# Four heads side by side in the product with v, denominators from summed probabilities

## The edit

Blocks now hold one key tile of four heads. Each head's product with v is 32 columns wide, and four heads fill one bank; groups of four heads alternate between the two ring banks. GpSimd adds the probabilities of key tiles 0 and 1, and of 2 and 3, head by head; products of 32 columns of ones with these sums gather the denominators of four heads in a PSUM bank of their own (for the last group tiles 2 and 3 go in unadded). VectorE inverts that bank in four quarters and multiplies. Scores have five banks, which the small products (`t2`, `mt`) share; 12 tiles of probabilities are held where 8 were; ScalarE's copies and VectorE's transposes of the denominators go.

```diff
-SLOTS = 8
-BANKS = 6
+SLOTS = 12
+BANKS = 5
+DEN = 5
...
-PV_STEP = {2 * i + 2: i for i in range(H // 2 - 1)}
-OUT_STEP = {HT * (g + 1) + 1: g for g in range(KT - 1)}
+NORMAL_STEP = {HT * g + 6: g for g in range(KT - 1)}
+OUT_STEP = {HT * g + 7: g for g in range(KT - 1)}
...
 def block_probs(b):
-    return [(2 * (b // 2) + c, 2 * (b % 2) + k) for k in range(2) for c in range(2)]
+    return [(HT * (b // HT) + j, b % HT) for j in range(HT)]
...
-        v = sb("v", [P, TT, HP, 3 * HD])
-        probs = sb("probs", [P, SLOTS, S])
+        v = sb("v", [P, TT, D])
+        probs = sb("probs", [P, 8, S])
...
+        def prob(h, k):
+            i = slot(h, k)
+            return first_probs[:, i, :] if i < HT else probs[:, i - HT, :]
...
-            def divide(g):
-                pool.wait_ge(den_set, g + 1)
-                pool.wait_ge(o_copied, HT * (g + 1))
-                nc.gpsimd.tensor_tensor(osb[:, g, :], osb[:, g, :], den_inv, ALU.mult).then_inc(o_set, 1)
+            def add_probs(g, part):
+                if part:
+                    pool.wait_ge(sum_read, 2 * g + 1)
...
+                for j in range(HT):
+                    h, k = HT * g + j, 2 * part
+                    pool.wait_ge(*bank_read("probs", h, k))
+                    pool.wait_ge(*bank_read("probs", h, k + 1))
+                    nc.gpsimd.tensor_tensor(prob_sum[:, j, :], prob(h, k), prob(h, k + 1), ALU.add).then_inc(sum_done, 1)
...
             negated_maxima(0)
             negated_maxima(1)
-            for g in range(2, KT):
-                negated_maxima(g)
-                divide(g - 2)
-            divide(KT - 2)
+            add_probs(0, 0)
+            negated_maxima(2)
+            add_probs(0, 1)
+            add_probs(1, 0)
+            negated_maxima(3)
+            add_probs(1, 1)
+            add_probs(2, 0)
+            add_probs(2, 1)
+            add_probs(3, 0)
...
                 for h, k in block_probs(b):
-                    at = 2 * HD * (h % 2)
-                    mm = nc.tensor.matmul(ring[0][at:at + 2 * HD, :], v[:, k, i, HD * (h % 2):HD * (h % 2 + 2)], probs[:, slot(h, k), :], start=(k == 0), stop=(k == TT - 1))
+                    at = HD * (h % HT)
+                    mm = nc.tensor.matmul(ring[g % 2][at:at + HD, :], v[:, k, HD * h:HD * (h + 1)], prob(h, k), start=(k == 0), stop=(k == TT - 1))
                 mm.then_inc(pv_done, 1)
+            def sum_keys(g, source, first, last):
+                if first and g:
+                    pe.wait_ge(den_set, 4 * g)
+                for j in range(HT):
+                    mm = nc.tensor.matmul(bank[DEN][HD * j:HD * (j + 1), :], ones[:, 0:HD], source(j), start=first, stop=last)
+                return mm
+            def summed_probs(g, part, last):
+                pe.wait_ge(sum_done, HT * (2 * g + part + 1))
+                sum_keys(g, lambda j: prob_sum[:, j, :], part == 0, last).then_inc(sum_read, 1)
...
                 if b:
                     probs_v(b - 1)
+                if b % HT == 3:
+                    summed_probs(b // HT, 0, False)
+                if b % HT == 1 and b > 1:
+                    summed_probs(b // HT - 1, 1, True)
...
+            sum_keys(KT - 1, lambda j: prob(H - HT + j, 2), False, False).then_inc(sum_read, 1)
             probs_v(H - 1)
+            sum_keys(KT - 1, lambda j: prob(H - HT + j, 3), False, True).then_inc(den_part, 1)
...
             for b in range(H):
-                if b >= 2:
-                    act.wait_ge(pv_done, b - 1)
-                for h, k in block_probs(b):
+                if b >= 3:
+                    act.wait_ge(pv_done, b - 2)
+                for j, (h, k) in enumerate(block_probs(b)):
+                    if b >= 3:
+                        act.wait_ge(sum_done, HT * ((b - 3) // 2) + j + 1)
                     exponentials(h, k)
-                if b in PV_STEP:
-                    copy_pv(PV_STEP[b])
...
-            def turn_sums(i):
...
-            def invert_sums(g):
...
+            def invert_sums(g, q):
+                if q == 0:
+                    dve.wait_ge(*((sum_read, 2 * g + 2) if g < KT - 1 else (den_part, 1)))
+                nc.vector.reciprocal(den_inv[:, q * P:(q + 1) * P], bank[DEN][:, q * P:(q + 1) * P]).then_inc(den_set, 1)
+            def divide(g):
+                dve.wait_ge(den_set, 4 * (g + 1))
+                dve.wait_ge(pv_done, HT * (g + 1))
+                nc.vector.tensor_tensor(osb[:, g, :], ring[g % 2][:, :], den_inv, ALU.mult).then_inc(o_set, 1)
...
             for b in range(H):
-                if b + LEAD < H:
-                    for t in range(TT):
+                for t in range(TT):
+                    if b + LEAD < H:
                         head_max(b + LEAD, t)
-                if b in PV_STEP:
-                    turn_sums(PV_STEP[b])
-                    if PV_STEP[b] % 2:
-                        invert_sums(PV_STEP[b] // 2)
+                    if b in NORMAL_STEP:
+                        invert_sums(NORMAL_STEP[b], t)
+                if b in NORMAL_STEP:
+                    divide(NORMAL_STEP[b])
```

More of the change, by code:

```diff
@@ L66, in ring_uses @@
     uses = [("proj", m, r, c) for m, r in PAIRS_KQ for c in range(2)]
[L67 to L71, removed]
+    return uses + [("v", t) for t in range(TT)]
 def within_step(h):
@@ L100, in ring_turns @@
     for i, use in enumerate(ring_uses()):
-        k = i % 2 if use[0] == "proj" else 0 if use[0] == "v" else 1
+        k = i % 2
         at[use] = (k, count[k])
@@ L116, in block_probs @@
 def block_probs(b):
-    return [(2 * (b // 2) + c, 2 * (b % 2) + k) for k in range(2) for c in range(2)]
+    return [(HT * (b // HT) + j, b % HT) for j in range(HT)]
 def bank_uses():
-    uses = [("max", h, t) for h in range(LEAD) for t in range(TT)]
+    uses = []
+    for kind, *which in AFTER_QK:
+        if kind == "max":
+            uses += [("max", which[0], 2 * which[1] + i) for i in range(2)]
+        elif kind != "v":
+            uses.append((kind, *which))
     for b in range(H):
@@ L128, in bank_uses @@
                 uses.append(("max", b + LEAD, t))
+        uses += within_step(b)
+        uses += after_step(b)
     return uses
@@ L147, in slot @@
 def slot(h, k):
-    b = 2 * (h // 2) + k // 2
-    return (4 * b + block_probs(b).index((h, k))) % SLOTS
+    return (HT * (HT * (h // HT) + k) + h % HT) % SLOTS
 GU = turns([(u, f) for f in range(FT) for u in "gu"], 4)
@@ L188, in block_kernel @@
         mrow = sb("mrow", [P, 2, S], F16)
-        rden = sb("rden", [P, S // HD])
         y32 = sb("y32", [P, 2, S])
-        den_turned, den_inv = y32[:, 0, :], y32[:, 1, :]
+        den_inv = y32[:, 1, :]
+        first_probs = qhl[:, :, :, :, :].rearrange("p i c a s -> p (i c a s)").bitcast(F32).rearrange("p (n s) -> p n s", n=HT)
+        prob_sum = qb[:, :, :, :].rearrange("p i c s -> p (i c) s")
         gact, hf = qb[:, 0, :, :], qb[:, 1, :, :]
@@ L217, in block_kernel @@
         wp = probs_flat.rearrange("p (k n) -> p k n", k=KT)
-        above = v[:, :, :, :].rearrange("p t i c -> p (t i c)")[:, 0:KT * D].bitcast(F16).rearrange("p (k n) -> p k n", k=KT)
+        above = v[:, :, :].rearrange("p t d -> p (t d)").bitcast(F16).rearrange("p (k n) -> p k n", k=KT)
         below = osb[:, :, :].rearrange("p t d -> p (t d)").bitcast(F16).rearrange("p (k n) -> p k n", k=KT)
@@ L230, in block_kernel @@
         x2_squares = osb[:, :, :]
-        ux = v[:, :, :, :].rearrange("p t i c -> p (t i c)")[:, 0:KT * D].bitcast(F16).rearrange("p (q k s) -> p q k s", q=2, k=KT)
+        ux = v[:, :, :].rearrange("p t d -> p (t d)").bitcast(F16).rearrange("p (q k s) -> p q k s", q=2, k=KT)
         inv_all = rope[:, 0, :]
@@ L258, in block_kernel @@
         nm_step, nm_set, mrow_in = sem("nm_step"), sem("nm_set"), sems("mrow_in", KT)
-        pv_done, o_copied, den_turn, den_inverse, den_set, o_set = (sem(s) for s in ("pv_done", "o_copied", "den_turn", "den_inverse", "den_set", "o_set"))
+        pv_done, sum_done, sum_read, den_part, den_set, o_set = (sem(s) for s in ("pv_done", "sum_done", "sum_read", "den_part", "den_set", "o_set"))
         ot_hi, ot_lo = sem("ot_hi"), sem("ot_lo")
@@ L333, in maxima @@
             def maxima(g):
-                sp.wait_ge(*ring_read("mt", g))
+                sp.wait_ge(*bank_read("mt", g))
                 sp.dma_start(qS[96:128, g * HT:(g + 1) * HT, :],
@@ L346, in _ @@
             maxima(3)
-            sp.wait_ge(*ring_read("t2", 2 * KT))
+            sp.wait_ge(*bank_read("t2", 2 * KT))
             load_group(0)
@@ L352, in _ @@
             sp.wait_ge(pick_in, 16)
-            sp.wait_ge(pv_done, H)
+            sp.wait_ge(sum_read, 2 * KT)
             load_group(2)
@@ L375, in _ @@
             inverse(0)
-            pool.wait_ge(emb_done, 1)
-            nc.gpsimd.memset(v[:, :, :, HD:2 * HD], 1.0).then_inc(memory_set, 1)
             inverse(1)
@@ L384, in negated_maxima @@
```

(97 more changed lines are left out.)

## The program it belongs to

```python
x = x_norm_modulated(x, cond)                      # first block, quantised projection of cond
nx = ada_rmsnorm(x, time_emb, ...)                 # S = 512 tokens, D = 512
q, k, v = (nx @ w + b for each of wq, wk, wv)      # H = 16 heads of HD = 32; rotary on q and k
probs = softmax(q @ k.T / sqrt(HD))                # per head, 512 x 512
attn = (probs @ v).reshape(b, s, D)
x = x + attn @ wo + bo
nx = ada_rmsnorm(x, time_emb, ...)
return x + gelu(nx @ w_gate) * (nx @ w_up) @ w_down
```

## Baseline

| | |
|---|---|
| median of 3 runs | 309.55 us (309.3 to 311.4) |
| profiled execution, its own time | 307.04 us |
| its span (slowest core; 302.6 to 304.9 on the eight) | 304.8 us |
| TensorE busy | 275.5 us, 90% |
| VectorE busy | 181.5 us, 60% |
| ScalarE busy | 142.5 us, 47% |
| GpSimd busy | 12.4 us, 4% |

### Profiler output for the unedited kernel

One profiled execution on the slowest core, in us unless ns is written; L12 is line 12 of the kernel. 1 busy time (PEld: TensorE's weight loads), 2 busy tenths in 40 slices (PEclk: granted clock), 3 DMA queues, 4 the chain that ended last, 5 costly groups with the idle time before them and its releaser, 6 DMA issues.

```text
span 304.8 us, 3806 instructions; the slowest of 8 cores (302.6 to 304.9 us)
## 1 busy us (share of the span) xinstructions
PE 275.5 (90%) x1420; PEld 134.5 (44%) x1420; DVE 181.5 (60%) x284; ACT 142.5 (47%) x226; POOL 12.4 (4%) x26
## 2 busy tenths in 40 slices
PE   0379959999999998999998898999999999999995
PEld 0279933446445443222323453444444444444442
DVE  0195979897999578862427769973525343431113
ACT  1624756543416475768877715651515151421110
POOL 0002100000000002010100020000000000000000
PEclk9999999998799999999999899999999999999999
DMA  3999998199920050004904132196000000000003
GB/s 103 340 342 337 333 312 249 34 121 121 121 32 9 19 206 0 19 0 117 313 3 156 52 110 97 25 335 260 4 1 0 0 2 0 0 2 0 0 0 138
DMA packets 8272, 32.86 MB, mean 108 GB/s; under 512 B 1184, under 2 KB 4896, under 8 KB 6176
## 3 DMA queue, kind: packets, MB, share of 16 engines
q1 hardware_dynamic: 8256, 32.64, 38.0%
HBM read 27.92 MB, written 1.05 MB: 95 GB/s over the span
## 4 chain that ended last, share of the span: by engine, by line
PE 72%; DVE 11%; DMA 7%; ACT 5%; issue 2%; SPq 2%; POOL 0%; DVEq 0%; ACTq 0%; POOLq 0%
PE ring L417 19%; PE pair L652 13%; PE pair L417 12%; PE ring L539 9%; DVE mx L1071 4%; DMA mods_w<-in_t 4%; PE pair L425 3%; PE pair L509 3%; PE pair L507 3%; DMA attn_area<-qhl 2%; PE pair L549 2%; PE pair L609 2%; PE pair L458 2%; PE ring L609 2%; ACT osb L798 1%
## 5 line engine op out<-in xcount | busy, mean ns | idle before, releaser
L1071 DVE TENSOR_REDUCE mx<-pair 128x1 f32<-128x512 f32 x64 | 39.4, 682 | 7.5 <-PE pair L507 7.2
L652 PE MATMUL pair<-hT,attn_area 128*128 128x512 f16 x192 | 43.6, 379 | 0.0
L417 PE MATMUL pair<-nx,attn_area 128*128 128x512 f16 x168 | 38.1, 379 | 1.0 <-DVE nx L1017 0.5
L417 PE MATMUL ring<-nx,attn_area 128*128 128x512 f16 x168 | 37.4, 379 | 0.0
L791 ACT ACTIVATE probs<-pair 128x512 f32<-128x512 f32 x64 | 33.1, 603 | 2.8 <-PE pair L509 2.5
L539 PE MATMUL ring<-probs,v 128*64 128x512 f32 x128 | 31.0, 604 | 2.1 <-ACT osb L798 2.0
L652 PEld LDWEIGHTS pair<-hT,attn_area 128*128 128x128 f16 x192 | 18.8, 98 | 22.7
L417 PE MATMUL ring<-nx,wqkvo 128*128 128x512 f16 x96 | 24.0, 416 | 3.3 <-DVE nx L1015 3.1
L417 PEld LDWEIGHTS pair<-nx,attn_area 128*128 128x128 f16 x168 | 16.0, 98 | 22.0 <-DVE nx L1017 2.9
L872 ACT CAST hT<-qb 128x512 f16<-128x512 f32 x16 | 9.9, 618 | 33.4 <-DVE qb L1223 32.0
L417 PEld LDWEIGHTS ring<-nx,attn_area 128*128 128x128 f16 x168 | 16.4, 98 | 19.8
(11 more groups left out here) (141 smaller groups left out, 349.7 us busy)
## 6 DMA issues: line engine op xcount, KB each, us to landing
mods_w<-in_gud SPq DMA_DIRECT2D x4, 1536.0 KB, 9.2
mods_w<-in_t SPq DMA_DIRECT2D x1, 3072.0 KB, 15.1
attn_area<-qhl SPq DMA_DIRECT2D x24, 128.0 KB, 6.9
stage<-in_gud SPq DMA_DIRECT2D x2, 1536.0 KB, 7.7
probs<-in_gud SPq DMA_DIRECT2D x2, 1536.0 KB, 8.2
probs<-in_w_proj SPq DMA_DIRECT2D x4, 512.0 KB, 9.2
mods_w<-in_t SPq DMA_DIRECT2D x1, 2048.0 KB, 19.1
attn_area<-in_wqkvo SPq DMA_DIRECT2D x2, 1024.0 KB, 23.8
```

Of the source, the lines that this page charges most:

```text
L417: mm = nc.tensor.matmul(ps, lhs(p, k), rhs(q, k), start=(k == 0 and p + q == 0), stop=(k == KT - 1 and (p, q) == PARTS[-1]))
L652: mm = nc.tensor.matmul(bank[m], wdn[:, f // GF % 4, p, f % GF, m * P:(m + 1) * P], hT[:, q, f % 3, :], start=(f == 0 and p + q == 0), sto ...
L1071: nc.vector.tensor_reduce(mx[:, h, t:t + 1], bank[n], AX_X, ALU.max).then_inc(bank_free[n], 1)
```

## Expected

TensorE was taken to set the pace in the attention steps. Early steps 4.9 us saved and 6.3 lost, late steps and tail 2.1 saved: net about 1 us, 308.5 us, range 303.5 to 313.5.

## Timing with the edit

Run time went up by 3.9%.

The changed kernel takes 321.69 us (median of 6 runs, 321.0 to 323.69), the kernel before 309.88 us beside it. The ratio is 1.0391, 95% interval 1.0356 to 1.0425: slower by 3.9%, where no change was forecast (308.5 us, 303.5 to 313.5).

The account below looks back on a forecast made before the run.

Parts of the forecast that it names:

- the forecast for the late steps: From step 9, four parts of GpSimd's adds in a row, 20 us, set the pace: 25.5 us until the last sums, against 29.7.
- Four heads side by side halve the product with v: On TensorE, a block of the product with v takes 0.97 us instead of 1.94; sixteen blocks make 15.5 us, before 31.0.
- The products of ones: On TensorE, nine sets of ones products for the denominators add 8.7 us; after them TensorE still saves 6.8 us.
- The wait for late adds costs step 5 about 1.8 us: GpSimd's adds, 1.27 us each, gate the exponentials; the one after the third group of maxima starts late, costing about 1.8 us.
- The forecast's own slower case: Waits don't overlap as reckoned: late steps win nothing, step 9 held up as step 5; about 314 us; chance of slower 0.27.
- The first group's inversions hold up step 7 by 4.5 us: VectorE's first group of inversions, 4.4 us, falls among step 6's maxima and holds step 7 up by about 4.5 us.
- the tail grows by 2.1: From the last product with v to the output's low half: 4.8 us becomes 6.9 us.
- the steps up to the last score product of step 8: The forecast's early steps: 4.9 us saved and 6.3 us lost.

## Afterwards

### Why the prediction was wrong

The main cause of the measured slowdown is the place of the adds in GpSimd's program. They stand behind the negation of the maxima, which must wait for the last head's maxima in step 8 (of steps 0 to 15). GpSimd idled 9.9 us, then at 137.9 us started adds that could have started at 133.9, when their inputs were there and their buffer was free. ScalarE's exponentials waited for the slots that the adds read, and TensorE, at the products of ones with the sums (which give the denominators), for 4.07 us at a stretch in step 9; for the same reason step 5 took 1.7 us longer than it had to. With only those calls reordered, the ratio to the kernel before fell from 1.039 to 1.008: 3.1 of the 3.9 points.

The step that failed is the forecast for the late steps: that from step 9 the adds in a row set the pace and TensorE's work fits inside their time. The steps of the argument, on core 0 (its span grew from 303.2 to 314.6 us):

- *Four heads side by side halve the product with v.* It held: a block of it (four probability tiles) takes 1.06 us where 0.97 was estimated and where two heads at a time took 1.94, and the product as a whole went from 31.0 to 17.9 us. The Trainium skill, "TensorEngine Tiling (Array Packing)", section Theoretical Speedup, gives up to 4 times for 32 columns and up to 2 for 64; the trace agrees in the step from the one to the other, 1.94 to 1.06. With the new way to the denominators taken out the kernel ran at 0.963 of the time before; as it then makes no denominators at all, this bounds what the quarters can win. The products of ones cost 10.2 us where 8.7 were forecast, some records of both at the low clock, so that TensorE was spared 2.9 us in place of 6.8; with the adds moved, at the full clock, it was 4.5.
- *The wait for late adds costs step 5 about 1.8 us.* It held for that step: with the adds ahead it was 1.7 us shorter (5.6 us to 3.9 from one block to the next). The late adds also cost 2.0 us in the three steps behind, for which the forecast had nothing: 0.6 at the products of ones that read these sums, the rest in records at the low clock.
- *From step 9 four parts of adds in a row set the pace, 25.5 us to the last sums against 29.7 before.* This step failed, and with it the forecast. From the last score product of step 8 to the end of the last sums 33.9 us went by (135.9 to 169.8 us); read in the same way, it was 30.1 before. Only the first part of the adds is waited for; it stretched the way from the ninth block of the product with v to the tenth from 3.2 us to 9.0. Behind it the adds set no pace: with a second buffer they no longer waited for the products of ones, and the steps took the same time (21.0 us from the tenth block to the last, 21.2 with one buffer). TensorE was busy for 19.2 of these 21.2 us, and its work had hardly shrunk (20.2 of 21.6 us before): four sets of products of ones, about 1 us each, replace most of what six smaller blocks save. The wait at step 9 therefore came on top of that work, where the forecast had let the work run inside the adds' 20 us. The forecast's own slower case named this, step 9 held up as step 5 is and the late steps winning nothing; it put it at about 314 us.
- *The first group's inversions hold up step 7 by 4.5 us, and the tail grows by 2.1.* The mechanism was right, the sizes were not. The hold-up is 2.5 us at the full clock (6.16 us between two blocks against 3.67 when the inversions were replaced by copies); the tail, from the last sums to the output's low half, took 5.7 us, 0.9 more than before. A quarter's inversion took 0.92 us, and 0.85 in a row, where 1.1 was estimated. Without inversions, and with the adds ahead, the ratio is 0.988.
- *Nothing in the sum stood for the granted clock.* Behind the waits the clock fell to its lower level, 1.2 GHz: the records of a block of the product with v stretched from 1.06 to 1.94 us, and stretches of 10 us in the steps show 0.83 to 0.85 where all showed 1.00 before. The time is that of the slowest core: core 4 had the low clock behind the wait of step 5 as well, and took 39.1 us from the first block to the ninth where core 0 took 36.9. With the adds ahead the longer records show only on four cores, behind the waits for the inversions (35.7 us from the first block to the ninth, 33.1 on the others); with the denominators left out the steps show 1.00 throughout on core 0.
- *Nothing in the sum stood for the stage ahead of the steps.* The first product with v came 2.2 us later relative to the first product for maxima. Moving the first small product out of the five score banks did not change that. With six banks the first six products for maxima ran in a row, and with five the sixth waited for VectorE; that this is the cause is argued and not shown.

By the forecast's own parts: the steps up to the last score product of step 8 came out 2.1 us longer (1.4 forecast), from there to the last sums 3.8 us longer (4.2 shorter forecast), the tail 0.9 longer (2.1 forecast), the stage ahead 2.2 and the rest of the span 2.4 longer (nothing forecast). That the first of these came so near was luck: the late adds cost 3.8 us there and not 1.8, the inversions 2.5 and not 4.5, and the two misses cancelled.

### What to carry to other kernels

When work moves to an idle engine, look at its program order before its busy time: GpSimd started adds that were ready at 133.9 us only at 137.9, behind the wait that stands ahead of them, and two calls in the wrong place cost 9.5 us with GpSimd idle for 87% of the time. When TensorE has to wait for another engine and then has work of its own that must be done in any case, add the wait to that work; let the two overlap only if something else can fill the wait. Price the blocks behind a forecast wait of TensorE at either level of its clock, as the records there (1.06 or 1.94 us) show both.

### What the runs showed of the hardware

The granted clock fell behind the same waits on some cores and not on others. With only the adds moved, TensorE waited 0.43, 0.8 and 1.57 us within step 7 on core 0 and on core 3 alike; the block of the product with v behind these waits took 1.06 us on core 0 and 1.94 on core 3, as at 2.4 and at 1.2 GHz; the granted clock from 127 to 130 us was 1.00 on core 0 and 0.50 on core 3.

VectorE's subtraction for the output's low half, which reads two tiles from SBUF, took 1.71 us beside GpSimd's adds and 0.75 without them, and the four adds beside it 5.40 instead of 4.95 (changed kernel, core 0):

```profile
150.86 5.40 POOL L409 TENSOR_TENSOR qb<-probs 128x512 f32<-128x512 f32 x4 [1.23 <-PE pair L569]
150.96 1.71 DVE L1144 SCALAR_TENSOR_TENSOR nx<-osb,vecs,nx 128x512 f16<-128x512 f32 x1 [2.22 <-ACT nx L832]
...
164.81 0.75 DVE L1144 SCALAR_TENSOR_TENSOR nx<-osb,vecs,nx 128x512 f16<-128x512 f32 x1 [2.73 <-ACT nx L832]
```

The Trainium skill, "SBUF — State Buffer", section Who interferes with whom, says that a VectorE instruction with two SBUF inputs contends with a GpSimd instruction that reads SBUF; the trace agrees. VectorE's maxima, which read PSUM, took 0.68 us with and without adds beside them.
